# Attention plus a routed mixture of experts on one core: scatters paced one per quarter block, result sums split into load and add, three weight buffers, a first table of 18 blocks

**Trace summary.** The page is one execution under the profiler, slowest core; times in us unless marked ns, Lnnn a source line. Parts: engine busy times, 40 slices in busy tenths (PEclk is TensorE's granted clock), DMA queues, the critical chain, the costliest instruction groups (busy, mean ns, idle before and its releaser), DMA issues.

```text
span 919.4 us, 17168 instructions
## 1 busy us (share of the span) xinstructions
PE 741.8 (81%) x5180; PEld 505.8 (55%) x5180; DVE 625.4 (68%) x2126; ACT 505.9 (55%) x1033; POOL 526.0 (57%) x756
## 2 busy tenths in 40 slices
PE   1799898989998999899997786743888999967770
PEld 1566565655565656566654554522666777745550
DVE  3677688778877877788874785632766677755563
ACT  1476665656576656666754664511656677634430
POOL 5324557786778776868764376175445555533333
PEclk9999988999899979899998799766999999988785
DMA  5554544454554545444332364373776666666675
GB/s 176 121 144 107 135 116 138 107 158 120 143 130 137 136 127 136 128 110 106 93 96 97 130 225 147 123 228 107 218 262 233 213 198 239 237 221 209 195 243 183
DMA packets 152292, 146.54 MB, mean 159 GB/s; under 512 B 53403, under 2 KB 108584, under 8 KB 152040
## 3 DMA queue, kind: packets, MB, share of 16 engines
q1 hardware_dynamic: 140808, 121.57, 45.0%
q0 software_dynamic: 9088, 19.68, 6.4%
q10 hardware_dynamic: 2304, 4.20, 1.2%
HBM read 81.56 MB, written 40.86 MB: 133 GB/s over the span
## 4 chain that ended last, share of the span: by engine, by line
PE 40%; issue 17%; DVE 15%; DMA 7%; POOL 7%; SPq 6%; ACT 4%; another core or an unknown queue 3%; POOLq 0%; DVEq 0%; ACTq 0%
PE pt L618 6%; PE po L629 6%; SPq L386 5%; POOL ys L1374 4%; PE ps L605 4%; PE pm L638 3%; DMA qd<-nm 3%; DVE mx L986 2%; PE pm L596 2%; DMA w1o<-wsd 2%; DVE bst L891 2%; DVE sl L1245 2%; PE pm L651 1%; SPq L458 1%
## 5 line engine op out<-in xcount | busy, mean ns | idle before, releaser
L1374 POOL DMA_INDIRECT ys<-yo,to x156 | 155.4, 996 | 153.4 <-DVE yo L1259 114.5
L818 ACT ACTIVATE P<-pt 77x512 f32<-77x512 f32 x256 | 151.7, 593 | 116.1 <-PE pt L618 103.0
L1367 POOL DMA_INDIRECT xs<-zz,idx x128 | 131.6, 1028 | 86.6 <-DVE idx L1133 29.2
L1245 DVE TENSOR_TENSOR sl<-sf,sh 128x512 fp32r<-128x512 f32 x156 | 107.6, 690 | 92.5 <-ACT sh L871 72.6
L986 DVE TENSOR_REDUCE mx<-ps 128x4 f32<-128x308 f32 x256 | 117.5, 468 | 38.5 <-PE ps L605 30.5
L618 PE MATMUL pt<-qd,kc 128*77 128x512 f32 x256 | 116.5, 455 | 17.4 <-DMA qd<-nm 11.7
L869 ACT ACTIVATE sf<-ps 128x512 f32<-128x512 f32 x78 | 46.6, 598 | 143.8 <-PE ps L541 56.1
L629 PE MATMUL po<-P,v 77*9 77x128 f32 x2048 | 108.0, 286 | 1.4 <-issue 1.4
L605 PE MATMUL ps<-kd,qc 128*128 128x308 f32 x256 | 101.2, 396 | 4.5 <-DVE mx L986 2.8
L1306 POOL TENSOR_SCALAR ve<-mv 128x4 f32<-128x4 f32 x48 | 12.2, 254 | 114.5 <-DVE mv L899 112.9
L605 PEld LDWEIGHTS ps<-kd,qc 128*128 128x128 f32 x256 | 51.2, 200 | 29.0 <-issue 15.0
(11 more groups left out here) (220 smaller groups left out, 1963.3 us busy)
## 6 DMA issues: line engine op xcount, KB each, us to landing
ws<-wsd SPq DMA_DIRECT2D x40, 512.0 KB
qd<-qc SPq DMA_DIRECT2D x128, 128.0 KB
xb<-xs SPq DMA_DIRECT2D x39, 288.0 KB
kd<-kc SPq DMA_DIRECT2D x128, 77.0 KB, 2.3
w1o<-wsd SPq DMA_DIRECT2D x19, 512.0 KB
w2o<-wsd SPq DMA_DIRECT2D x19, 512.0 KB
wsd<-ws SPq DMA_DIRECT2D x8, 1024.0 KB
y<-ys SPq DMA_DIRECT2D x32, 256.0 KB, 5.3
```

The lines of the kernel that those rows point to most:

```text
L818: eng.activation(P[k % 4][:, :], pT[k % 2][0:CS, :], ACT.Exp).then_inc(sems["p"], 1)
L1245: eng.tensor_tensor(sl[k % 6][:, :], sf[k % 3][:, :], sh[k % 6][:, :].bitcast(F), ALU.subtract).then_inc(sems["sl"], 1)
L1367: eng.indirect_dma_start(out=xs, out_offset=at, in_=zz[b][:, j % 4, :], in_offset=None).then_inc(sems[f"sw{b}"], 16)
L1374: eng.indirect_dma_start(out=ys, out_offset=at, in_=yo[u % NYO][:, q, :], in_offset=None).then_inc(sems[f"ys{u % NYO}"], 16)
```

**Old kernel.**

| | us |
|---|---|
| median of 3 runs | 923.31 (922.26 to 926.52) |
| the profiled execution, device time | 921.25 |
| its span, first to last instruction | 919.4 |

**Reference program.**

```
x = x + xattn(layernorm(x), ctx)        # 64 sequences of 128 tokens, D = 128; 16 heads of 8; 77 context rows
x = x + ffn(layernorm(x))
ffn(x):  xn = layernorm(x) * gamma + beta
         probs = softmax(xn @ router_w.T / 1.5);  w, idx = top_k(probs, 2)   # of 8 experts
         h = silu(xn @ W1[e]);  y = h @ W2[e]                                # 128 -> 512 -> 128
         out = sum over the two experts of w * y, plus the residual
```

**Modification.** Five parts, in the order of the diff.

1. **Scatters.** Once the block stage has begun, the remaining SW steps and all SA steps go into lists. After each M1 step one is put: first an SW if there is one, else one quarter of an SA (now four steps of one indirect DMA each) if its block is at least two behind; for blocks from 10 on two after the fourth quarter. On POOL each of them waits until PE has finished as many M1 as stand ahead of it in the list (`pace`).
2. **Sums.** CB is split in YL(c), SP's loads, and YA(c), DVE's adds and ACT's output DMA. From u = 29 on each block has one YL, and the YA of the one before. The landing that YL waits for is that of block K1 + 7 = 25 (it was 27) for c below 8 and of block 30 for c of 8 to 11.
3. **Weights.** Three buffers for each of W1 and W2; a load waits for the block three ahead of its own, not two.
4. **Table.** K1 is 18. Blocks 14 to 17 therefore use the shared bank `pm1` and the first table.
5. **YC** of blocks from 29 on is a copy on ACT; it was on DVE.

```
-K1 = 14
+K1 = 18
...
         out = []
         for j in range(8):
-            out += [("SW", c, j)] + gap(5 if c < NC - 4 else 2 if c < NC - 2 else 0)
+            out += [("SW", c, j)] + gap(5 if c < NC - 4 else 2)
...
             if step[:1] == ("TP",) and step[2] == 16:
-                tails[2] += gap(3) + rows(step[1])
+                if blocks:
+                    scatters.extend(("SW", step[1], j) for j in range(8))
+                else:
+                    tails[2] += gap(3) + rows(step[1])
...
+    blocks = True
+    scatters += [step for step in tails[2] if step]
+    tails[2] = []
+    results = []
     for step in expert_steps():
         put(step)
         if step[0] in ("M1", "M2"):
             go()
             go()
+        if step[0] == "YT":
+            results += [("SA", step[1], q) for q in range(4)]
+        if step[0] == "M1":
+            late = step[1] >= 10 and step[2] == 3
+            for _ in range(2 if late else 1):
+                if scatters:
+                    put(scatters.pop(0))
+                elif results and step[1] >= 2 + results[0][1]:
+                    put(results.pop(0))
+        if step[0] == "YT" and step[1] == NBLK - 1:
+            for step in results:
+                put(step)
...
+FIRST_SUM = 29
...
-    out = [("BX", 0), ("BW1", 0), ("BW2", 0), ("BW1", 1), ("BW2", 1), ("BX", 1), ("BX", 2), ("BT", 0)]
-    rest, sent = list(range(NC)), 0
-    summed = {31: [0], 32: [1], 33: [2], 34: [3], 35: [4], 36: [5], 37: [6, 8], 38: [7, 9]}
+    out = [("BX", 0), ("BW1", 0), ("BW2", 0), ("BX", 1), ("BW1", 1), ("BW2", 1), ("BX", 2), ("BW1", 2), ("BW2", 2), ("BT", 0)]
+    rest = list(range(NC))
+    loaded = added = 0
...
-            if f == 3 and u + 2 < NBLK:
-                out.append(("BW1", u + 2))
+            if f == 3 and u + 3 < NBLK:
+                out.append(("BW1", u + 3))
...
-        if f == 1:
-            for _ in range(0 if u < 6 else 2 if u in (13, 17, 21, 25) else 1):
-                if sent < min(u - 1, NBLK):
-                    out.append(("SA", sent))
-                    sent += 1
-            if u >= 2 and rest:
-                out.append(("RL", rest.pop(0)))
+        if f == 1 and u >= 2 and rest:
+            out.append(("RL", rest.pop(0)))
...
-        if f == 3:
-            out += [("CB", j, c) for j, c in enumerate(sum(summed.values(), [])) if c in summed.get(u, [])]
+        if f == 0 and FIRST_SUM <= u < NBLK:
+            if loaded > added:
+                out.append(("YA", added))
+                added += 1
+            out.append(("YL", loaded))
+            loaded += 1
...
-        w1 = ws[:, 0:2, :], tile(sb, "w1o", [128, 2, 512], R)[:, :, :]
+        w1 = [ws[:, 0:2, :]] + [t[:, :, :] for t in tile(sb, "w1o", [128, 2, 512], R, 2)]
...
-                w.wait_ge("M1", 4 * (u - 1))
+                w.wait_ge("M1", 4 * (u - 2))
...
-            def CB(j, c):
-                k = j % 4
-                w.wait_ge(f"so{k}", 16 * (j // 4))
-                last = K1 + 13 if c < 8 else K1 + 18 if c < 12 else NBLK - 1
+            def YL(c):
+                k = c % 4
+                w.wait_ge(f"so{k}", 16 * (c // 4))
+                last = K1 + 7 if c < 8 else K1 + 12 if c < 12 else NBLK - 1
...
+            def YC(u):
+                if u < FIRST_SUM:
+                    return
+                w.wait_ge("yT", u)
+                w.wait_ge("M2", 4 * u + 4)
+                w.wait_ge("yX", u - 1)
+                eng.copy(yT[u % 2][:, :], (pm[0], po)[u % 2][:, :]).then_inc(sems["yT"], 1)
...
+            def pace(*step):
+
+                w.wait_ge("S", scored[step])
+                w.wait_ge("M1", layered[step])
...
-            def SA(u):
+            def SA(u, q):
+                pace("SA", u, q)
                 w.wait_ge("yo", u + 1)
                 w.wait_ge("to", u + 1)
-                for q in range(4):
-                    at = bass.IndirectOffsetOnAxis(ap=to[u % (NYO + 4)][:, q:q + 1], axis=0)
-                    eng.indirect_dma_start(out=ys, out_offset=at, in_=yo[u % NYO][:, q, :], in_offset=None).then_inc(sems[f"ys{u % NYO}"], 16)
+                at = bass.IndirectOffsetOnAxis(ap=to[u % (NYO + 4)][:, q:q + 1], axis=0)
+                eng.indirect_dma_start(out=ys, out_offset=at, in_=yo[u % NYO][:, q, :], in_offset=None).then_inc(sems[f"ys{u % NYO}"], 16)
```

More of the change, by code:

```diff
@@ L100, in stage_order @@
     tails = [[], [], [], []]
-    out = []
+    out, blocks = [], False
+    scatters = []
     def put(step):
@@ L202, in expert_steps @@
                 out.append(("YC", u2))
[L203 to L211 removed]
+                if u2 + 3 < NBLK:
+                    out.append(("BW2", u2 + 3))
+        if f == 1 and u >= 2 and rest:
+            out.append(("RL", rest.pop(0)))
         if f == 2 and u + 3 < NBLK:
             out.append(("BX", u + 3))
[L214 to L218 removed]
+        if f == 0 and FIRST_SUM <= u < NBLK:
[4 more added lines that the diff above has]
+            loaded += 1
+    for c in range(loaded, NC):
+        out.append(("YL", c))
+        out.append(("YA", c - 1))
+    return out + [("YA", NC - 1)]
 def xattn_moe(nc, x, ctx_in, qw, qb, kw, kb, vw, vb, pw, pb, gam, bet, rwT, W1, W2, ident, sel, one24, iota, cst, tok, spare, out):
@@ L1247, in YC @@
             def YC(u):
+                if u >= FIRST_SUM:
+                    return
                 s = u % 2
```

52 lines of the change are left out of this document (24 added, 28 removed).

**Effect.** The edit saved 6.3% of the run time.

The change makes the kernel faster: a median of 866.87 us (866.12 to 869.31, four runs) against 924.91 us (922.26 to 929.21, four runs) for the kernel before beside it. The ratio is 0.937, with a 95% interval of 0.933 to 0.942. The forecast was 849.3 us, 17.6 us lower; the time lies inside the range of 834 to 880, but outside the 10 us around 849 that the prediction thought most likely.

The account below looks back on a forecast made before the run. PE bounds the clean stretch; elsewhere scatter rows on POOL and load waits at the sums. Terms -38.3, -9.8, -22.9 and -1.0 make -72.0: span 847.4, with 1.85 around it 849.3 us; range 834 to 880.

Parts of the forecast that it names:

- Rival A: Router stretch: the stalls stay, as scatter rows do not cause them; 888 us if all, 868 if half; chance 0.15.
- Rival B: Last nine blocks: sums stay bound by their loads, 10.85 us a block, +22.9, 872 us; chance 0.12.
- Scatters, one per M1: `yo` 3 to 8: pacing POOL's scatters removes the stalls their gapless rows cause; -38.3 us, bounds 0 and -44.
- with five per block it works off its backlog: Block stage: POOL keeps up, a scatter taking 1.26 us against a quarter's 1.70; no cost given.
- what would show it: Expected trace signs, among them no long "remote" idle on ACT and POOL's scatters never over two without a gap.
- Weights and table: `yo` 8 to 27: third buffer ends `w1o` waits, four more blocks below K1 cost 2.7 us; together -9.8 us.
- Sums: `yo` 27 to 36: loads land before their sums, nine blocks of 8.3 us in place of 97.6 us; -22.9 us.
- The ring of ACT and DVE: Sum blocks: ACT and DVE waiting on each other, 2.75 plus 5.7 us, rounded down to 8.3, bind over PE's 6.78.
- Rival C: Sum blocks: PE-bound if DVE and ACT overlap better than expected, 836 us; chance 0.10.
- The clock: Sum blocks: PE at 0.81 of its clock would need 8.4 us a block, so it costs nothing there.
- The end: From `yo` 36 on: ten scatters left after the last M1, 14.1 to 17.7 us where it was 16.9; -1 us.
- Rival D: Block stage: paced scatters hold `yo`'s ring if landings take over 9 us; 942 us at 12 us; chance 0.04.

Follow-up runs that it names:

- e1: The changed kernel with the order of its lists, but without POOL's wait on the M1 count ahead of its scatters: 891.24 us.
- e5: The kernel before with two small memsets behind each scatter of the last two x groups and the first eleven blocks: 915.26 us.
- e8: The kernel before with only a sixteenth of the weights loaded from the third block on: 912.58 us.
- e2: The changed kernel with two buffers for each of W1 and W2 in place of three: 876.82 us, ratio to before 0.950.
- e6: The changed kernel with never two scatters behind one M1, and sums in the loop only from block 35: 872.11 us.
- e3: The changed kernel with the first table of 14 blocks (K1 = 14) in place of 18: 864.69 us, ratio to before 0.940.
- e9: The changed kernel with later sum stores, a fifth scatter in every second block from 8, two extra ones in blocks 3 to 7: 857.24 us.
- e10: The changed kernel with later sum stores, extra scatters in blocks 3 to 7 and every second block from 8, and K1 = 14: 855.29 us.
- e7: The changed kernel with ACT issuing the output DMA of a sum two quarters later: 855.40 us, ratio to before 0.919.
- e4: The changed kernel with a group's load and its addition again at one step: 892.14 us.
- e11: The kernel before with four small memsets on POOL after every eighth scatter, up to block 29: 916.00 us.

**Why the prediction was right, and by what it missed.**

It was right in its sign, in its two mechanisms and in the sums that it gave for them, and 17.4 us too low in the span: -54.6 measured against -72.0. The time itself, 866.9, is by chance next to those of two rivals, 868 (A, half of the stalls stay) and 872 (B, the sums stay bound by their loads), and the columns show that neither came. Step by step:

*Scatters, one per M1.* Forecast -38.3, measured 87.4 to 49.6 = -37.8 us. The cause was taken from two coincidences in the trace; e1 (+30.2 us by one wait taken out), e5 (-32.6 us by gaps alone, and 29.1 us lost again where the gaps stop) and e8 (no change with a sixteenth of the weights) make it shown. Rival A is out for these stalls. What stays unknown is the mechanism on the chip: no row says what ACT, DVE and PE wait for, and e1 shows only that the work which ACT needs had been done.

That the sum is right to 0.5 us is partly luck. The blocks were forecast at 10.0, 21.7 (two), 10.0 and 7.45 us and took 8.2, 24.0, 8.7 and 8.7. And the stall from `yo` 6 to 7, priced at 27.7 us as the row's alone (the row there is 28 long, it begins with eight SW at 597.00), hid a wait of PE for `ws`. PE in order of time, before and in e5:

```profile
612.50 0.79 PE L723 MATMUL pm<-sh,ws 128*128 128x512 f32 x1 [7.46 <-DMA ws<-wsd]
```
```profile
600.82 0.80 PE L724 MATMUL pm<-sh,ws 128*128 128x512 f32 x1 [6.92 <-DMA ws<-wsd]
```

With the row gone and two weight buffers, `yo` 6 to 7 still takes 17.1 us in e5 and 17.0 in e2; with three buffers it takes 8.7. The prediction named this cover under the third buffer and gave it no number, so what it booked as scatters needs both parts.

*The step that failed is in this same part*: "with five per block it works off its backlog", put at nothing. I had set a scatter's 1.26 us against a quarter's 1.70, where POOL keeps up, and not worked out the block with five: 5 x 1.26 = 6.3 of 6.78 us, 93% of the time, with two scatters (2.52) in one quarter, so that the next ones follow without a gap. My own theory of the rows should have priced this. It cost 8.2 us of the 17.4, from 17 to 27 (76.0 against 67.8); e6 gives 68.1 without it. The sentence under "what would show it", that POOL's scatters never stand over two in a row, did not come: rows of five to ten are there from 616 us on.

*Weights and table.* Forecast -9.8, measured 144.7 to 144.2 = -0.5, which is the fifth scatter's 8.2 us and 1.1 us in blocks 8 to 17. The two terms behind the sum come out near their size. The third buffer was to take away 9.8 + 2.7 = 12.5 us from 8 to 27; without it e2, in its slowest execution, takes 11.6 us more there, and 3.7 more in 3 to 8. e8, which has hardly any weights to load, gains 7.1. The table of 18 costs about 3 us by e3 and by e9 with e10, as forecast (2.7). PE never waits for `w1o`, as forecast.

*Sums.* Forecast -22.9 and 8.3 us a block, measured -22.0 and 8.4. The ring of ACT and DVE, added up from rows of before, was right, and more so than the text made it: the terms sum to 2.75 + 5.7 = 8.45 us, and ACT's waits for the sum end 8.4 to 8.5 us apart (at 792.84, 801.29 and 809.73). The rounding down to 8.3 "for starts that overlap" was not needed. e7, which opens the ring, gives 7.2. e4 shows what the split of load and sum is worth: with both at one step the old 11 us return. Rival C (PE-bound, 6.78 us a block, 836 us) is the direction in which e7 goes, but the change itself doesn't get there. Rival B is out, since DVE no longer waits for a load. The clock was expected to cost nothing even at 0.81; it holds at 1.00.

*The end.* Forecast -1.0, measured +1.2. POOL's last scatter ends 17.8 us behind `yo` 36, just over the upper end of the forecast of 14.1 to 17.7, of which I had taken the middle; before it was 16.9:

```profile
849.87 0.96 POOL L1411 DMA_INDIRECT ys<-yo,to  x1 [0.30 <-issue]
```

The ten scatters behind the last M1 are there as forecast. The last M1 ends 4.1 us behind `yo` 36, and POOL waits 1.0 us for the last `yo` between them. Behind the last scatter it takes 14.0 us, where 13.7 were forecast.

*The first blocks.* Forecast 0, measured +4.7: 2.6 for `yo` 0 and 2.1 from 0 to 3. The first lies within what executions differ by (527.6 to 541.8 us over fourteen of them). It need not be all scatter: the four kernels with the old order have 530.9 us on average and the ten with the new one 534.3. The second comes in nearly all kernels with the new order (30.6 to 31.9 us for eight of ten) and in some with the old one (29.7, 30.0, 32.2, 31.3); it isn't settled.

Together 8.2 and 1.1 (8 to 27), 0.9 (27 to 36), 0.5 (3 to 8), 2.2 (end) and 4.7 us (first blocks) are the 17.4 us, up to rounding.

*Rival D* (the paced scatters hold `yo`'s ring) did not come: in the kernel after each write of `yo` comes at least 14.6 us after the start of the last scatter that it needs. PE's 8.4 us of waiting for `yo` in e11 are not this either. They are waits of the forward transposes for the shared bank, and the scatters that these writes need had started over 28 us before.

**What to carry to other kernels.**

Where GpSimd issues many indirect DMAs beside a busy stage, spread them over it by a count of the stage's own steps, and work out for the densest stretch, catch-up and what is due behind other GpSimd work too, how many then follow one another without a rest. Put the load and the use of a late step further apart than the load takes (22 us here), and an output DMA so late in the list of its engine that it finds its data ready (11 us). Look for waits that a stall hides before the whole stall is booked to one cause (the 7.46 us for `ws` here). And judge such edits by a clock of the stage, since a stall that is removed in one stretch can reappear in another (e5: -32.6 and +29.1 us, 6 us in the sum).
